# A macaron layer on one core: a prologue run half by half, one factor for two norms, and a last mixture run tile by tile

## The chip, the cores and the metric

The kernel runs on one core of a Trainium2 chip. The metric is device time in microseconds (us) of one execution. Three runs of the kernel before gave 1709.81, 1709.00 and 1709.72 us, a median of 1709.72 us. One more execution was profiled; all rows come from it.

## The reference, cut to what matters

`x` is 2 batches of 512 tokens with 512 features (1024 tokens, eight token tiles of 128).

```
x = x + 0.5 * ffn(layernorm(x))
x = x + mixer(layernorm(x))
x = x + 0.5 * ffn(layernorm(x))

ffn(x):   scores = 8 * softmax(x @ Wr.T + br)              # 8 experts
          low    = x @ A.T                                 # 8 experts of rank 16
          return 2 * sum over experts of (low @ B * score)
mixer(x): h = x * rsqrt(mean(x*x) + 1e-5) * norm_w         # a second norm, straight after the first
          gate, hidBC, dt = split(h @ in_proj.T)           # 8192, 8192 + 2*1024, 128 columns
          hid, B, C = split(silu(causal_conv(hidBC)))
          dt = softplus(dt + dt_bias);  hid_dt = hid * dt
          A_cs = cumsum(-exp(A_log) * dt) in chunks of 128 tokens
          y = (C B^T * exp(segsum)) hid_dt + C states(hid_dt, exp(A_cs)) + D * hid
          y = groupnorm(y * silu(gate)) * gnorm_w          # 8 groups
          return x + y @ out_proj.T                        # x: the layer-normed input of the mixer
```

So the mixer's own residual is its layer-normed input, and the whole stage gives `x + layernorm(x) + y @ out_proj.T`.

## The kernel before, in words

**Layout.** Tokens lie on partitions in the residual `XR` (eight tiles of 128 x 512) and, transposed, in `HTh` and `HTl`: the mixer's input `h` as a sum of two fp32r parts, because a product is made of three fp32r products (hi·hi, hi·lo, lo·hi; `project`, L441). "hi" parts are copies on ScalarE (`hi`, `split_hi`), "lo" parts are differences on VectorE (`lo`, `split_lo`).

**Stages.** Every engine has its own program in an order written out by hand, tied to the others by semaphores:

1. The prologue (0 to about 100 us). `stats`, `variance`, `normed` (VectorE, with a `pow` to -0.5 on GpSimd, `ln_factor`) make the layer norm of x. `ffn(0)` runs the first mixture: TensorE transposes a tile and makes `low` (136 columns: 128 low-rank ones and 8 logits), VectorE does the softmax in two halves of four tiles, TensorE multiplies by B (L481), VectorE adds into `XR` (L1007). Then the second layer norm (`normed(1, ·)`), its squares with a sum on ScalarE (L719), the mixer norm's factor (`mean_sq`, GpSimd `pow`), the product with `norm_w` (L1060), transposes and the split into `HTh`, `HTl` (L723, L1066). GpSimd adds the normed tiles into the residual (L1303). Then the first projections: `dt` for both batches, the first group's B and C, and the first hidden tile (`first`). The `dt` chain follows on all 1024 tokens at once: bias, Abs, Exp, Ln (a table load), maximum and sum, product with -exp(A_log), the running sum (L1098), the decay to the chunk's end (L756).
2. The scratch in DRAM. The running sums are written to `cs_d`; the decays of the chunks (`dtS[6]`) are written in four small transfers to `last_d` (L364) and read back for all partitions as `chunk_decays` (`EL`, L371). ScalarE and VectorE both wait for `last_in`, the landing of `EL`, ahead of the loop.
3. The loop: 8 groups of 8 channel tiles, about 17 us each. TensorE projects the next hidden tile and this tile's gate, makes scores times values (L577), chunk states (L554) and what states give (L584). VectorE does the causal convolution (L1025), which frees the PSUM bank the gate's projection needs. The state update (L1166) is what reads `EL`.
4. A tail after each group: `share(m, hf)` multiplies token tile m of the group by 2 x 4 tiles of `out_proj` (L607, 12 matmuls per half). ScalarE makes the hi part (`share_hi`, L788), VectorE the lo part (`share_lo`, L1121), then `add(m)` scales by the group's rms factor and adds to `XR` (L1210).
5. The last tail also takes the statistics of the third layer norm, and after it comes `ffn(1)`: the second mixture on all eight tiles, and each tile's rows are sent out as they are done.

SyncE issues every transfer, in the order of its program, and waits in between.

## Time and profile before

| what | value |
|---|---|
| median of three runs | 1709.72 us |
| the profiled execution, own time | 1709.04 us |
| its span (first to last instruction) | 1707.1 us |
| outside the span | 1.94 us |
| instructions | 35845 |
| VectorE busy | 1233.5 us, 72% |
| ScalarE busy | 1093.5 us, 64% |
| GpSimd busy | 851.7 us, 50% |

Starts of instructions are given in us from the span's start. The span is the profiled execution without what lies around it; it is 2.6 us below the median of the runs, so a sum made on the trace is carried over by these 2.6 us. "x4" in a row is a group of four instructions; the second number is the time from the first's start to the last's end. In brackets stands how long the engine was idle before and what ended that.

### The profile page before, as it was taken

Reading aid. Unit: us, or ns where it says so; the run is one execution under the profiler, and the core shown is the slowest. Engines: PE = TensorE matmul, PEld = TensorE weight load, DVE = VectorE, ACT = ScalarE, POOL = GpSimd, SP = SyncE. Lnnn points to the kernel's source line nnn. Section 1 sums busy time; section 2 is a strip of 40 time slices with the busy share of each in tenths; the row PEclk is TensorE's granted clock in tenths of the full one; section 3 lists DMA queues with packets and bytes.
Section 4 is the critical chain, followed back from the end, with each engine's and each line's share of the span. In section 5 each row is a group of like instructions: output and inputs, shape, how many; then the busy total and the mean of one; then the engine's idle time right before and its main releaser. Section 6 shows DMA issues by size and latency. Waiting matters only on the chain.

```text
span 1707.1 us, 35845 instructions
## 1 busy us (share of the span) xinstructions
PE 1629.1 (95%) x9728; PEld 1347.9 (79%) x9728; DVE 1233.5 (72%) x2301; ACT 1093.5 (64%) x2138; POOL 851.7 (50%) x557
## 2 busy tenths in 40 slices
PE   5779999999999999999999999999999999999998
PEld 3668878888788888888788887888888887888776
DVE  7658874788748885588747887488856887478855
ACT  2468862788438882588628884488726885378822
POOL 1327671477506763277614765067632776157720
PEclk9789999999999999999999999999999999999999
DMA  2044420344114440234204440144302442043301
GB/s 106 19 137 126 132 84 13 115 131 130 43 44 126 141 120 13 90 114 147 68 12 125 130 136 27 53 130 129 120 12 90 120 141 68 12 142 114 117 13 50
DMA packets 72536, 155.31 MB, mean 91 GB/s; under 512 B 9376, under 2 KB 25888, under 8 KB 72480
## 3 DMA queue, kind: packets, MB, share of 16 engines
q1 hardware_dynamic: 72480, 154.75, 29.4%
q14 instruction: 44, 0.36, 0.1%
q8 instruction: 12, 0.20, 0.0%
HBM read 152.09 MB, written 2.62 MB: 91 GB/s over the span
## 4 chain that ended last, share of the span: by engine, by line
PE 58%; DVE 26%; issue 9%; ACT 3%; DVEq 2%; DMA 1%; POOL 1%; ACTq 0%; SPq 0%; POOLq 0%
PE psP L441 24%; PE psD L607 17%; DVE hidT L1025 13%; PE psD L577 6%; PE psX L584 4%; DVE scores L1137 4%; DVE hid_dt L1147 3%; PE psX L533 1%; DVE C_T L1025 1%; DVE yg_split L1121 1%; PE psX L625 1%; PE psD L481 1%; PE psR L449 1%; ACT scores L812 1%; PE psP L471 1%
## 5 line engine op out<-in xcount | busy, mean ns | idle before, releaser
L441 PE MATMUL psP<-hT_hi,wt_gate 128*128 128x512 f32 x1024 | 350.9, 404 | 17.4 <-DVE hidT L1025 17.4
L441 PE MATMUL psP<-hT_hi,wt_hid 128*128 128x512 f32 x1024 | 349.9, 403 | 1.5 <-DVE wt_hid L954 1.5
L607 PE MATMUL psD<-wo_hi,yg_split 128*128 128x512 f32 x1024 | 324.6, 392 | 13.6 <-DVE yg_split L1121 6.9
L812 ACT ACTIVATE scores<-scores,neg_cs_tok 128x128 f32<-128x128 f32 x1024 | 319.0, 389 | 0.8
L1025 DVE SCALAR_TENSOR_TENSOR hidT<-psP,conv_w,hidT 128x511 f32<-128x511 f32 (+2 forms) x384 | 286.8, 747 | 27.4 <-ACT hidT L671 4.1
L1320 POOL TENSOR_SCALAR_AFFINE_SELECT scores<-cs_rows 128x1024 f32<-128x1024 f32 x128 | 140.6, 1122 | 286.6 <-PE psD L577 236.0
L1342 POOL TENSOR_TENSOR hid_dt_decay<-hid_dt,decay_tok 128x384 f32<-128x384 f32 x128 | 104.5, 835 | 336.5 <-DVE hid_dt L1147 297.5
L441 PEld LDWEIGHTS psP<-hT_hi,wt_gate 128*128 128x128 f32 x1024 | 193.3, 189 | 81.7 <-DVE hidT L1025 43.7
L788 ACT ACTIVATE yg_split<-yg 128x512 fp32r<-128x512 f32 x128 | 80.4, 629 | 263.1 <-PE psD L607 209.8
L607 PEld LDWEIGHTS psD<-wo_hi,yg_split 128*128 128x128 f32 x1024 | 192.2, 188 | 59.1 <-issue 11.4
L441 PEld LDWEIGHTS psP<-hT_hi,wt_hid 128*128 128x128 f32 x1024 | 192.5, 188 | 39.8 <-issue 1.9
L441 PE MATMUL psP<-hT_lo,wt_gate 128*128 128x512 f32 x512 | 201.1, 393 | 0.0
L441 PE MATMUL psP<-hT_lo,wt_hid 128*128 128x512 f32 x512 | 199.7, 390 | 0.0
L607 PE MATMUL psD<-wo_lo,yg_split 128*128 128x512 f32 x512 | 199.4, 390 | 0.0
L1121 DVE TENSOR_TENSOR yg_split<-yg,yg_split 128x512 fp32r<-128x512 f32 x128 | 106.9, 836 | 122.7 <-ACT yg_split L788 122.7
L1137 DVE TENSOR_TENSOR scores<-scores,psR 128x512 f32<-128x512 f32 x256 | 163.3, 679 | 1.4 <-ACT scores L812 1.4
L913 POOL TENSOR_TENSOR yg<-yg,decay_in 128x768 f32 (+1 forms) x63 | 137.1, 2176 | 47.7 <-DVE decay_in L1191 39.8
L1313 POOL TENSOR_TENSOR sum_sq<-sum_sq,yg_squared 128x1024 f32<-128x1024 f32 x64 | 156.3, 2443 | 5.0
L1147 DVE TENSOR_TENSOR hid_dt<-psX,dt_tok 128x512 f32<-128x512 f32 x128 | 83.1, 686 | 104.1 <-PE psX L533 102.8
L922 POOL TENSOR_TENSOR yg<-yg,silu_gate 128x1024 f32 (+1 forms) x63 | 150.3, 2386 | 1.0
L671 ACT ACTIVATE hidT<-psP,conv_b,conv_w 128x512 f32<-128x512 f32 x128 | 98.4, 769 | 76.9 <-PE psP L441 60.6
L812 ACT ACT_TABLE_LOAD x64 | 82.1, 1283 | 83.5 <-POOL scores L1320 83.4
(156 smaller groups left out, 2838.5 us busy)
## 6 DMA issues: line engine op xcount, KB each, us to landing
cs_rows<-running_sums SPq DMA_DIRECT2D x128, 512.0 KB, 5.5
decay_rows<-running_sums SPq DMA_DIRECT2D x128, 192.0 KB, 3.3
raw_hid<-in_in_proj_t SPq DMA_DIRECT2D x66, 256.0 KB, 2.6
raw_gate<-in_in_proj_t SPq DMA_DIRECT2D x64, 256.0 KB, 5.8
wo_raw<-in_out_proj_t SPq DMA_DIRECT2D x64, 256.0 KB, 2.9
residual<-in_x SPq DMA_DIRECT2D x2, 1024.0 KB, 6.6
raw_b<-in_in_proj_t SPq DMA_DIRECT2D x8, 256.0 KB, 2.7
raw_c<-in_in_proj_t SPq DMA_DIRECT2D x8, 256.0 KB, 2.8
```

The source lines that it names most:

```text
L441: last = pe.matmul(dst, w, h[:, a, cols], start=(n == 0), stop=(n == 3 * KD - 1))
L607: mm = pe.matmul(psD[:, m % 2], y, w[:, kt], start=(hf == 0 and n == 0), stop=(hf == 1 and n == 11))
L812: last_i = act.activation(LM[:, h, b, c], LM[:, h, b, c], ACT.Exp, bias=nct[:, k, bass.ds(2 * t + h, 1)])
L913: e.tensor_tensor(y4[:, :, 1:NCH], y4[:, :, 1:NCH], E[:, :, 1:NCH], ALU.add).then_inc(y_step, 1)
L922: e.tensor_tensor(y, y, sg[:], ALU.mult).then_inc(y_step, 1)
L1025: dve.scalar_tensor_tensor(out=dst[:, d:S], in0=src[:, 0:S - d], scalar=cw[:, bass.ds(ct, 1), TAPS - 1 - d], in1=dst[:, d:S], op0=ALU.mult ...
L1121: dve.tensor_tensor(YS[:, hf, 1], YG[:, 4 * hf:4 * hf + 4, m * P:(m + 1) * P], YS[:, hf, 0].bitcast(F32), ALU.subtract).then_inc(ys_ok, 1)
L1137: dve.tensor_tensor(LM[:, h, b], LM[:, h, b], psR[:, b].rearrange("p (c i) -> p c i", c=NCH), ALU.mult).then_inc(m_ok[h], 1)
L1147: dve.tensor_tensor(by_head(HC[:, ch]), by_head(psX[:, b].rearrange("p (c i) -> p c i", c=NCH)), dtk[:, ch, bass.ds(2 * t, 2)].unsqueeze(3 ...
L1313: pool.tensor_tensor(SQ[:], SQ[:], YQ[:], ALU.add).then_inc(y_step, 1)
L1320: pool.affine_select(out=LM[:, h].rearrange("p b c i -> p (b c) i"), in_=CSB[:, h], compare_op=ALU.is_ge, fill=EXP_MASKED, base=0, pattern ...
L1342: pool.tensor_tensor(by_head(XD[:, b]), by_head(HC[:, ch]), dck[:, ch, bass.ds(2 * t, 2)].unsqueeze(3).to_broadcast([P, NCH - 1, 2, HP]), ...
```

## The change

**Prologue.**

- `dtS[6]` moves to the place of `silu_gate` and is set at the very start.
- Layer norms are made on ScalarE, as one Identity with a scale and a bias per token (`shifted`): `XR * rs + nb`, with `nb = -mean * rs` from VectorE (`ln_shift`). Norm and transposed copy alternate tile by tile.
- The mean square of a layer-normed row is var / (var + eps). So both norms in a row are one factor, `((1 + eps) var + eps*eps)^-0.5`: the squares (L719) and the second round of `pow` go. GpSimd makes both factors in one `pow` of 2 x 4 columns, `ln_factor(3, 2, ...)`.
- The residual becomes `XR * (1 + rs) + nb` on ScalarE (`residual`) in place of the eight additions on GpSimd (L1303).
- `low` stays in PSUM, two tiles to a bank; the eight copies (L964) go. Four transposed tiles are kept, not two.
- The order is written out, so that the second half of the tokens lies behind the first: `h` of tiles 0 to 3 is made, then `dt`, the first hidden tile, B and C of batch 0 are projected while `h` of tiles 4 to 7 is made, then batch 1's. The `dt` chain (Abs, Exp, Ln, product, running sum, decay) is done for each batch.
- The lo parts of the first weights are made on GpSimd (`first_lo`), ahead of `ln_factor(3, ...)` in its program, one more (`raw_h`, second) after `ln_factor(4, ...)`.
- In the first group the B transposes come ahead of the C·B products.

**Scratch.** SyncE writes the running sums in two halves, issues both `cs_rows` reads as soon as they are down, and only then writes the chunks' decays; `EL` is read ahead of `decay_rows`. ScalarE waits ahead of the loop for the writes alone; VectorE's wait for `last_in` moves into the tile, to just ahead of the state update.

**Last tail.** `ffn(1)` is gone. The second mixture is cut into single tiles and woven into the shares: step 2m comes after `share(m, 0)`, step 2m + 1 after `share(m, 1)`, and six steps on TensorE (seven on the others) come after the last share.

```
 # SyncE
-            sp.wait_ge(cs_ok, 1)
-            sp.dma_start(cs_d, dtS[4][:]).then_inc(scratch_out, 16)
-            sp.wait_ge(dt_act, 5)
+            for b in range(NB):
+                sp.wait_ge(cs_ok, b + 1)
+                sp.dma_start(cs_d[:, b * S:(b + 1) * S], dtS[4][:, b * S:(b + 1) * S]).then_inc(scratch_out, 16)
+            sp.wait_ge(scratch_out, 16 * NB)
+            sp.wait_ge(h_ok, NT)
+            cs_rows(0, 0)
+            cs_rows(0, 1)
+            sp.wait_ge(dt_act, 7)
             ... (four writes to last_d)
-            sp.wait_ge(scratch_out, 16 * (1 + 2 * NB))
-            sp.wait_ge(h_ok, NT)
-            cs_rows(0, 0)
-            cs_rows(0, 1)
-            decay_rows(0)
+            sp.wait_ge(scratch_out, 16 * 3 * NB)
             sp.dma_start(EL...).then_inc(last_in, 16)
+            decay_rows(0)

 # ScalarE, ahead of the loop
-            act.wait_ge(last_in, 16)
-            act.wait_ge(scratch_out, 16 * (1 + 2 * NB))
+            act.wait_ge(scratch_out, 16 * 3 * NB)

 # VectorE
-            dve.wait_ge(last_in, 16)          # ahead of the loop
                 dve.tensor_copy(ST[:, :, 0], psX[:, :, 0:P]).then_inc(st_step, 1)
+                dve.wait_ge(last_in, 16)      # in the tile

 # TensorE, first projections (old order: dt0 bc00 dt1 bc01, bc10 bc11, h0 h1, all after h of eight tiles)
+            first("dt0"); first("h0"); first("bc00"); h_first(4); h_first(5)
+            first("bc10"); h_first(6); h_first(7)
+            first("dt1"); first("bc01"); first("bc11"); first("h1")

 # ScalarE, middle of the prologue (new)
+            residual(0..3); exp(negA); dt_exp(0); mixer_normed(4), (5); h_turned(4); mixer_normed(6)
+            h_turned(5); mixer_normed(7); hid_taps(0); h_turned(6), (7); dt_log(0)
+            first_taps(0, 0); first_taps(1, 0); residual(4..7); hi(raw_g); dt_exp(1); dt_log(1)
+            first_taps(0, 1); decay_to_end(0); first_taps(1, 1); hid_taps(1); decay_to_end(1)

 # VectorE, same stretch (new)
+            mixer_argument(1); dt_biased(0); mixer_shift(1); weighted/h_lo (4..7)
+            hid_conv_first(0); bc_conv_first(0, 0); running_sums(0); dt_biased(1); bc_conv_first(1, 0)
+            running_sums(1); bc_conv_first(0, 1); bc_conv_first(1, 1); hid_conv_first(1)

 # GpSimd (new)
+            first_lo(raw_d); first_lo(raw_h, 1); first_lo(raw_f[0]); first_lo(raw_f[1])
+            ln_factor(3, 2, slice(0, 4)); ln_factor(4, 2, slice(4, 8)); first_lo(raw_h, 2)

 # last tail, mixture(step); a tile j takes part at step 2j + lag
+  TensorE: lag 7 product with B, 6 transpose of the scored tile, 4 low product, 3 transposes
+  ScalarE: share_hi first; lag 6 copy, 4 exp, 3 copy of the transposes, 2 shifted(XH)
+  VectorE: share_lo first; lag 1 add, stats, aggregate, argument, (GpSimd pow), ln_shift
+           lag 4 softmax and scored; lag 7 add into XR
```

## Rows read from the trace of the kernel before

**Rows 1.** The page: busy time of each engine; then the group of the convolution.

```profile
PE 1629.1 (95%) x9728; PEld 1347.9 (79%) x9728; DVE 1233.5 (72%) x2301; ACT 1093.5 (64%) x2138; POOL 851.7 (50%) x557
...
L1025 DVE SCALAR_TENSOR_TENSOR hidT<-psP,conv_w,hidT 128x511 f32<-128x511 f32 (+2 forms) x384 | 286.8, 747 | 27.4 <-ACT hidT L671 4.1
```

**Rows 2.** Stretches: each engine's busy us, then granted clock, DMA share, GB/s.

```profile
40.00:60.00 20.00, 7.50 (x29) 5.50 (x30) 17.39 (x32) 9.30 (x23) 14.24 (x10) 0.52 0.04 13
100.00:120.00 20.00, 15.50 (x72) 12.24 (x73) 11.19 (x23) 14.65 (x29) 3.29 (x4) 0.91 0.58 162
```

**Rows 3.** Waits, 88 to 125 us: who waited for whom, us, times, longest.

```profile
ACT yg L796 <- DMA chunk_decays<-chunk_decay: 9.9, 1, 9.9
PE psP L441 <- DVE hidT L1025: 4.4, 1, 4.4
```

**Rows 4.** The chain that ended last: start, us, what; the first two projections.

```profile
60.90 4.66 PE psP L441 x12
65.56 2.76 PE psD L441 x12
```

**Rows 5.** Timeline, 36 to 124 us: start, us, engine, line, operation, count.

```profile
36.78 1.01 POOL L1283 TENSOR_TENSOR ln_factor<-ln_var,minus_half 128x4 f32<-128x4 f32 x1 [21.81 <-DVE ln_var L944]
...
74.41 1.28 ACT L749 ACT_TABLE_LOAD   x1
...
79.03 2.29 DVE L1098 TENSOR_TENSOR_SCAN dt_step<-dt_step,dt_step 128x1024 f32<-128x1024 f32 x1
...
80.03 1.28 ACT L756 ACT_TABLE_LOAD   x1
...
85.36 1.07 ACT L766 ACTIVATE dt_tok<-psR 128x512 f32<-128x512 f32 x2
...
89.26 1.28 ACT L734 ACT_TABLE_LOAD   x1
...
93.69 0.61 ACT L681 ACTIVATE wt_hid<-raw_hid 128x512 fp32r<-128x512 f32 x1
...
99.77 0.49 PE L441 MATMUL psP<-hT_hi,wt_hid 128*128 128x512 f32 x1 [1.49 <-DVE wt_hid L954]
...
109.01 0.76 ACT L671 ACTIVATE hidT<-psP,conv_b,conv_w 128x512 f32<-128x512 f32 x1
...
112.55 0.72 PE L441 MATMUL psP<-hT_hi,wt_gate 128*128 128x512 f32 x1 [4.41 <-DVE hidT L1025]
...
123.08 0.48 PE L441 MATMUL psP<-hT_hi,wt_hid 128*128 128x512 f32 x1
```

**Rows 6.** Groups by line, 0 to 110 us: busy us, mean ns, idle before.

```profile
L1303 POOL TENSOR_TENSOR residual<-residual,normed_first 128x512 f32<-128x512 f32 x8 | 12.5, 1591 | 0.0
```

**Rows 7.** Timeline of the last tail, 1640 to 1680 us.

```profile
1640.67 0.49 PE L607 MATMUL psD<-wo_hi,yg_split 128*128 128x512 f32 x1
...
1662.78 0.63 ACT L788 ACTIVATE yg_split<-yg 128x512 fp32r<-128x512 f32 x1 [2.09 <-PE psD L607]
...
1664.05 0.69 DVE L937 BATCH_NORM_STATS2 bn_st<-residual 128x6 f32<-128x512 f32 x1
...
1679.10 0.75 DVE L1210 SCALAR_TENSOR_TENSOR residual<-psD,rms_factor,residual 128x512 f32<-128x512 f32 x1 [3.48 <-PE psD L607]
```

**Rows 8.** Timeline of the second mixture, 1687 to 1704 us.

```profile
1687.41 0.60 PE L431 MATMUL psR<-ident,normed_second 128*128 128x128 f32 x4
...
1688.78 0.60 PE L431 MATMUL psR<-ident,normed_second 128*128 128x128 f32 x4
...
1693.29 0.19 DVE L971 TENSOR_TENSOR logits<-low,br_rows 128x32 f32<-128x32 f32 x1
...
1694.73 3.89 PE L481 MATMUL psD<-B_mix_T,low_scored_T 128*128 128x512 f32 x8 [1.43 <-ACT low_scored_T L705]
1694.88 0.90 DVE L986 TENSOR_TENSOR low_scored<-low,score 128x128 f32<-128x128 f32 x4
...
1703.67 0.69 DVE L1007 TENSOR_TENSOR residual<-residual,psD 128x512 f32<-128x512 f32 x1 [0.17 <-PE psD L481]
```

More of the change, by code:

```diff
@@ L721, in _, with shifted, x_normed, x_turned @@
-            for k in range(NT):
+            def shifted(dst, k, part, made):
+                return act.activation(dst, XR[:, k], ACT.Identity, scale=rs[:, part, k:k + 1],
+                                      bias=nb[:, part, k:k + 1]).then_inc(made, 1)
+            def x_normed(k):
+                act.wait_ge(nb_ok, k // 4 + 1)
+                shifted(MX[0].XH[:, k], k, 0, x1_ok)
+            def x_turned(k):
+                full(act, f"xT0{k}")
+                if k >= 4:
+                    full(act, f"low0{(k - 4) // 2}")
+                act.activation(flat(MX[0].TT[:, k % 4]), bank(f"xT0{k}"), ACT.Copy).then_inc(free_sem(f"xT0{k}"), 1)
@@ new lines, in decay_to_end @@
+            def decay_to_end(b):
+                act.wait_ge(cs_ok, b + 1)
+                for k in range(NCH * b, NCH * (b + 1)):
+                    e = act.activation(dtS[5][:, k * P:(k + 1) * P], dtS[4][:, k * P:(k + 1) * P], ACT.Exp,
+                                       scale=-1.0, bias=dtS[4][:, (k + 1) * P - 1:(k + 1) * P])
+                e.then_inc(dc_ok, 1)
+            x_normed(0)
+            x_normed(1)
+            x_turned(0)
+            x_normed(2)
+            x_turned(1)
@@ new lines, in _ @@
+            for q in range(2):
+                act.wait_ge((rawb_in, rawc_in)[q], 16)
+                hi(raw_f[q], WTf[q], wtb_hi)
+            mixer_normed(0)
+            mixer_normed(1)
+            h_turned(0)
+            mixer_normed(2)
+            h_turned(1)
+            mixer_normed(3)
+            h_turned(2)
+            h_turned(3)
+            for k in range(4):
+                residual(k)
+            act.wait_ge(tab_in, 16 * 6)
+            act.activation(negA[:], negA[:], ACT.Exp).then_inc(a_exp, 1)
@@ new lines, in _ @@
+            dt_exp(0)
+            mixer_normed(4)
+            mixer_normed(5)
+            h_turned(4)
+            mixer_normed(6)
+            h_turned(5)
+            mixer_normed(7)
+            hid_taps(0)
+            h_turned(6)
+            h_turned(7)
+            dt_log(0)
+            first_taps(0, 0)
+            first_taps(1, 0)
+            for k in range(4, NT):
+                residual(k)
+            act.wait_ge(rawg_in, 16)
+            hi(raw_g, WTg, wtg_hi)
+            dt_exp(1)
@@ L884, in tail @@
                 share_hi(g, 0, 1, last)
+                if last:
+                    share_hi(g, 1, 0, last)
+                    for step in range(1, 2 * NT + 7):
+                        if step + 2 < 2 * NT:
+                            share_hi(g, (step + 2) // 2, step % 2, last)
+                        mixture(step)
+                    return
                 if not last:
@@ L1223, in tail @@
                 share_lo(g, 0, 1)
+                if last:
+                    share_lo(g, 1, 0)
+                    for step in range(1, 2 * NT + 7):
+                        if step + 2 < 2 * NT:
+                            share_lo(g, (step + 2) // 2, step % 2)
+                        if step == 1:
+                            mean_squares()
+                            dve.wait_ge(r_ok, g + 1)
+                        mixture(step, add, added)
+                    return
                 if not last:
```

726 lines of the change are left out of this document (433 added, 293 removed).

## The prediction

> **What bounds the kernel now.** I read the page's first part first: TensorE is busy for 95% of the span [rows 1], and the change leaves all its large products alone. So only the ends can give anything: about 123 us before the second channel tile starts, and the last tail with the second mixture. The stretches show how open the prologue is: from 40 to 60 us TensorE works 7.5 of 20 us at a mean granted clock of 0.52, about its lower level of 1.2 GHz, and from 100 to 120 us still 15.5 of 20 [rows 2]. The waits name the largest hole: ScalarE stood 9.9 us at its first instruction of the loop (L796) until the chunk decays had landed, and TensorE then stood 4.4 us at the first gate, for the convolution behind ScalarE's tap [rows 3]. Last I read the timeline for when each station is reached [rows 5] and the end for what the last 66 us are made of [rows 7, 8]. There TensorE works without a gap through the shares (1640.7 to 1679.1), and the second mixture follows with the last addition at 1703.67, ending at 1704.36. The last landing ends the span at 1707.1, 2.7 us later.
>
> **Prologue up to the first `dt` projection.** Now 60.9 us [rows 4]. The new order as far as I can lay it out with durations of the trace: each tile costs ScalarE a `shifted` and a copy. A `shifted` has a scale and a bias from memory; the nearest row with both is the tap, 0.76 us, the nearest without is a copy, 0.61 us [rows 5]. I take 0.78 (bounds 0.61 and 0.85). With the copy of 0.60 that is 1.38 us per tile, just the pace that TensorE keeps in the mixture now (1687.41 to 1688.78, 1.37 us [rows 8]). So the mixture itself isn't made faster; its halves overlap. The first half's softmax is through at about 23 us, its products with B at 31, the second half's `scored` at 33.7, and the statistics of tiles 0 to 3 at 35.9, about where the `pow` of before starts (36.78 [rows 5]).
>
> Then the `pow` is late: GpSimd must first make the lo parts of B and C's weights, whose hi parts ScalarE makes only after its second `scored` (about 36 us). No row has such a subtraction on GpSimd; the nearest is its addition of 512 columns, 1.59 us [rows 6], the lower bound is VectorE's time for that size, 0.69 us. I take 1.2 each, so 38.1 instead of 36.0, a wait of 2.1 us that sits on the path (0.3 to 3). The `pow` of 8 columns, 1.0 to 1.65 us, I take at 1.6: 39.7. What is saved behind it is sure: the squares, their `mean_sq` and the second `pow` are gone (in the old trace `h` starts 11 us after the first `pow`), and the eight GpSimd additions, 12.5 us beside VectorE's `h` [rows 6], are now four `residual` on ScalarE per half, where they have cover. `h` of tiles 0 to 3 then takes four rounds of `shifted`, product, transposes at the low clock, copy, lo, 2.6 us each: 50.3. `dt0` starts there, 10.6 us ahead of now. After 5 us without matmuls TensorE will be at its lower level again, so I take 4.66 us for it, as now, and 2.76 for each after it [rows 4].
>
> **From there to the loop.** The lead melts, since TensorE's later halves wait in line: h0, bc00, two tiles of `h`, bc10, two tiles of `h` give `dt1` at 66.7. VectorE comes out of `h` at the same time and has 2.3 (hid convolution, three steps of 0.75 [rows 1]) + 2.3 (B) + 2.5 (running sum of batch 0: half the scan's 2.29 and two steps) + 0.8 (bias) ahead of it: the second half's bias is ready at 74.6. ScalarE from there: Abs 0.6, Exp 0.6, Ln 0.6 and two table loads of 1.28 [rows 5] to 79.0; the running sum is ready at 81.5, against 81.3 now (79.03 + 2.29 [rows 5]). So ten microseconds of lead are gone by that station. ScalarE goes on: tap, table load, decay (0), two taps, decay (1), to 85.4, exactly when it begins its copies of `dt_tok` now (85.36). The six copies take 3.9 us (to 89.26 [rows 5]) with TensorE warm; now TensorE comes from a rest and every 8 transposes cost 1 us, so I take 5.4: 90.8. Table load, four and two Silus, the copy of the weights: 96.0, where now it is 94.3 (93.69 + 0.61). Two things on TensorE's side are better: the lo part of that weight is on GpSimd at once, and the B transposes come first. The first `hid_next(0)` starts at 98.8, against 99.77.
>
> The Trainium skill ("ScalarE: Activation LUTs", What ACT_TABLE_LOAD costs) puts a switch at about 2.66 us, a load of 1.28 and a drain of 1.38. Here 1.29 us pass from the load's start at 74.41 to the next instruction's, so by the page two more switches would cost 2.8 us more than my sum has. The same page's section on table sets has Exp and Ln in one set, one load for both; this trace loads again for the Exp at 80.03 after the Ln's load at 74.41 [rows 5], so I count by the trace; by the page the order Ln, Exp, Ln, Exp would save up to 3.8 us of loads.
>
> **The wait that goes.** Now ScalarE is ready at 94.3 and starts at 104.2 [rows 3, 5]. New: it waits for the scratch writes only. They are issued at 85.4, now 83.9, and took until 92.8 to land; with the 1 MB of `cs_rows` ahead of them I take 95 (93 to 98). So ScalarE starts at 96.0, 8.2 us earlier. Now from that start the tap's start (109.01) is 4.8 us, TensorE's gate 8.3 us, the second tile (123.08) 18.9 us later [rows 5]. New, `hid_next(0)` at 98.8 puts hid_dt at 104.0, the first convolution at 106.3, the second, after two score products, at 109.9, gate(1) and what follows 6.2 us after that: second tile at 116.1. `EL` lands at about 105, ahead of the state update at about 112, which has the cover of two convolutions; it would have to be 7 us later to show. The prologue gives 123.1 - 116.1 = **7.0 us** (4 to 10: the lower end if the writes land at 98 and the GpSimd parts cost 1.6 each, the upper if TensorE's clock doesn't drop and `h` goes at 2 us a round).
>
> In the loop the wait for `last_in` is one more per tile on VectorE, satisfied, in a place where VectorE waits for its own write anyway: 0 (at 0.05 us in 63 tiles, 3 at most).
>
> **The last tail.** TensorE's work isn't made less, it is moved between shares that had no gap. Per tile: transposes and low product 1.37 us [rows 8], one transpose group 0.12, product with B 0.9 (3.89 over four tiles with waits in it is 0.97 [rows 8]). Up to the end of share (7, 1) six tiles have the first, five the second, four the third: 8.2 + 0.6 + 3.6 = 12.4 us. Two idle times: at tile 0 the chain add, statistics, aggregate, argument, `pow`, shift, `shifted` ends 0.8 us after the share, at tile 1 `shifted` stands behind the Exp of tile 0 and its table load, 1.4 us. So share (7, 1) ends at 1640.7 + 38.4 + 12.4 + 2.2 = 1693.7, now 1679.1 [rows 7].
>
> In the middle TensorE takes 5.48 + 2.39 = 7.9 us a tile. VectorE, from the share's end: 0.7 wait for ScalarE's hi part, lo 0.69, add 0.75, statistics 0.69 [rows 7], aggregate and argument 0.45, `pow` 1.1 (1.01 [rows 5]), shift 0.2, add of the mixture 0.69, lo 0.69, softmax and `scored` 2.1: 8.1 of which 0.7 are wait. So 7.4 against 7.9; it is just covered. The softmax: 1.59 us from logits (1693.29) to `scored` (1694.88) with the Exp in it, then 0.29 and the step that frees [rows 8].
>
> After share (7, 1) tile 7 has its whole chain before it, alone: add to shift 3.3, an add 0.7, softmax of tile 6 up to its Exp 0.9, `shifted` 0.8, transposes 0.65, copy 0.65, low product 1.15, softmax 2.15, transpose and copy 0.6, product with B 1.2, add 0.7 = 12.8. The last add ends at 1706.5, now at 1704.36 (1703.67 + 0.69). The tail **costs 2.1 us** (-0.5 if the idle times don't show, 5 if the small steps need more than 0.22 us each).
>
> **Sum.** 1707.1 - 7.0 + 2.1 = 1702.2 of span; with 1.9 outside it 1704.1 against the profiled 1709.04, a difference of -4.9, and from the median 1709.7 - 4.9 = **1704.8**.
>
> **Rivals.**
> - *Both ends go well.* TensorE keeps its upper level through `h` and the transposes (each 8 at 0.5 us), GpSimd's lo parts take 0.8: 3 us more from the prologue, and the tail is even. 1700. For it: in the tail clock and pace are steady. Against: after 4.4 us of rest at 112.5 the next matmul runs at half pace.
> - *The wait changes its name.* The four small writes stand behind 1 MB of reads on the same rings, and ScalarE, later than now by its loads, waits for them to 99 or 100; or the first half's lead is lost earlier. Prologue -3.5, tail +2.5: 1708.7. For it: the running sum comes no earlier than now. Against: TensorE's own station (98.8) covers 2 us of such a delay.
> - *Slower: VectorE becomes the tail's bound.* It has 7.4 us a tile against 7.9. The mixture's steps of 128x8 and 128x1 stand in a chain of some ten dependent ones, each waiting for the one before. If they, with `pow` and Exp, take 2.0 us more than I have from rows of four tiles, VectorE needs 9.4 a tile: six tiles late by 1.5 each and 2.0 more in the last chain are 11 us, so 1716. It decides from 7.9 us of work a tile; from 8.6 the whole gain is gone (six times 0.7, and 0.7 to 1.2 at the end). Against it: the steps of four tiles stand 0.22 us apart, and one tile can't need more than four.
>
> **How the numbers follow.** About 0.2% (3.4 us) is what a measurement tells here from no change. Forecast 0.50 (1702 to 1707.5: 0.42 below 1706.3, 0.08 within), both ends well 0.17 (faster), the wait that changes its name 0.22 (0.19 within, 0.03 just slower), VectorE bound 0.11 (0.10 slower, 0.01 within). Faster 0.59, same 0.28, slower 0.13. The range for 8 in 10 leaves a tenth of each end: 1699.8 to 1710.5.
>
> **What would show it.** Right: ScalarE's first instruction of the loop at about 96 us and no wait for the chunk decays; the running sum of batch 1 at 81 to 82; the `pow` of the mixer's norm at 38 behind GpSimd's subtractions; the second tile at 116; in the tail shares with mixture steps between them and TensorE without gaps from the third tile on, share (7, 1) ending near 1687 in the new span (1693.7 less 7.0), and 12.8 us to the last add. Wrong: gaps in front of the shares with VectorE as releaser (third rival), L796 waiting for DMA past 98 (second), a second tile before 113 (first), or another length of the 63 tiles in between.

## The result, and the profile after

The changed kernel takes **1695.49 us** (median of four runs, 1692.91 to 1698.17), the kernel before 1709.76 (1709.0 to 1711.21): a ratio of 0.9915, 95% interval 0.99 to 0.9929. It is faster by 14.3 us. The forecast was 4.9 us, 1704.8, with a range from 1699.8 to 1710.5: the direction was right, the size and the range were wrong.

The profiled run of the changed kernel is the fastest of its four (1692.91, span 1691.0), so the two profiles differ by 16.1 us and the medians by 14.3. The page gives the first hint that something happened that the forecast doesn't have; each line is an engine's busy time and count, or a group by line with its busy time, mean and idle time ahead ([rows 1] of before):

```profile
PE 1625.8 (96%) x9728; PEld 1344.6 (80%) x9728; DVE 1228.7 (73%) x2327; ACT 1115.4 (66%) x2171; POOL 849.3 (50%) x558
...
q14 instruction: 15, 0.12, 0.0%
...
L1203 DVE SCALAR_TENSOR_TENSOR hidT<-psP,conv_w,hidT 128x511 f32<-128x511 f32 x378 | 282.6, 748 | 23.5 <-DVE hidT L1203 1.2
```

The busy times of TensorE and VectorE fell by 3 to 5 us only; the rest of the 16.1 is idle time that went. The second line is a DMA queue that brings instructions: packets, MB and share. On the page of the kernel before it reads

```profile
q14 instruction: 44, 0.36, 0.1%
```

More than this I had not looked at there. Three stretches hold the whole difference, with TensorE's first weight load for the second tile (`hid_next`) and for the first output share of the last tail as their borders, 0.03 us ahead of the product's row:

| stretch | before | after | difference | forecast |
|---|---|---|---|---|
| span's start to second tile | 123.05 | 111.75 | -11.3 | -7.0 |
| second tile to first share of the last tail | 1507.05 | 1503.13 | -3.9 | 0 |
| first share to the end | 76.98 | 76.12 | -0.9 | +2.1 |

**Prologue.** Timeline of the changed kernel: start, us, engine, line, operation, count ([rows 4, 5] of before):

```profile
38.03 1.63 POOL L1519 TENSOR_TENSOR ln_factor<-ln_argument,minus_half 128x8 f32<-128x8 f32 x1
...
49.11 0.68 PE L444 MATMUL psP<-hT_hi,wt_dt 128*128 128x512 f32 x1
...
70.70 0.73 DVE L1214 TENSOR_SCALAR dt_step<-psP,dt_bias 128x512 f32<-128x512 f32 x1
...
72.11 1.28 ACT L814 ACT_TABLE_LOAD   x1
73.41 0.63 ACT L814 ACTIVATE dt_step<-dt_step 128x512 f32<-128x512 f32 x1
74.06 1.28 ACT L819 ACT_TABLE_LOAD   x1
...
76.67 1.28 ACT L824 ACT_TABLE_LOAD   x1
...
77.26 1.23 DVE L1225 TENSOR_TENSOR_SCAN dt_step<-dt_step,dt_step 128x512 f32<-128x512 f32 x1
...
81.74 1.06 ACT L895 ACTIVATE dt_tok<-psR 128x512 f32<-128x512 f32 x2
...
86.92 1.28 ACT L799 ACT_TABLE_LOAD   x1
...
91.35 0.61 ACT L751 ACTIVATE wt_hid<-raw_hid 128x512 fp32r<-128x512 f32 x1
...
94.30 0.47 PE L444 MATMUL psP<-hT_hi,wt_hid 128*128 128x512 f32 x1
...
98.61 0.76 ACT L741 ACTIVATE hidT<-psP,conv_b,conv_w 128x512 f32<-128x512 f32 x1
...
102.16 0.50 PE L444 MATMUL psP<-hT_hi,wt_gate 128*128 128x512 f32 x1
...
111.78 0.48 PE L444 MATMUL psP<-hT_hi,wt_hid 128*128 128x512 f32 x1
```

The reader sees here that every station is reached, in the forecast's order, and all of them from `dt` on earlier than it said. The waits from 88 to 112 us (who waited for whom: us, times, longest; [rows 3] of before) show that of the 9.9 us only 1.0 is left, now for the scratch writes (0.9 to 2.3 us in the later profiles of kernels with this prologue and the wait inside the loop), and TensorE's 4.4 us at the gate are 0.4:

```profile
ACT yg L924 <- DMA chunk_decay<-dt_step: 1.0, 1, 1.0
...
PE psP L444 <- DVE hidT L1203: 0.4, 1, 0.4
```

The stretches that answer [rows 2]: from 40 to 60 us TensorE now works 17.4 of 20 us and its mean granted clock is 0.83, not 7.5 us and 0.52.

```profile
40.00:60.00 20.00, 17.43 (x71) 12.65 (x72) 13.37 (x28) 12.57 (x21) 1.64 (x1) 0.83 0.00 0
100.00:120.00 20.00, 19.59 (x131) 16.44 (x130) 17.11 (x33) 16.45 (x35) 8.24 (x7) 1.00 0.56 185
```

**Last tail.** Timeline of the changed kernel, the start of share (1, 0), tile 7's addition, its shift, ScalarE's Exp for tile 6 and normalising of tile 7, the last addition ([rows 7, 8] of before):

```profile
1625.42 0.49 PE L675 MATMUL psD<-wo_hi,yg_split 128*128 128x512 f32 x1
...
1676.71 0.75 DVE L1452 SCALAR_TENSOR_TENSOR residual<-psD,rms_factor,residual 128x512 f32<-128x512 f32 x1 [0.85 <-PE psD L675]
...
1679.25 0.16 DVE L1104 SCALAR_TENSOR_TENSOR ln_shift<-ln_factor,bn_ag 128x1 f32<-128x1 f32 x1 [0.66 <-POOL ln_factor L1519]
...
1680.52 0.21 ACT L1005 ACTIVATE score_exp<-logits 128x8 f32<-128x8 f32 x1 [1.75 <-DVE logits L1126]
1680.63 0.80 ACT L755 ACTIVATE normed_second<-residual,ln_shift,ln_factor 128x512 f32<-128x512 f32 x1
...
1687.88 0.69 DVE L1435 TENSOR_TENSOR residual<-residual,psX 128x512 f32<-128x512 f32 x1 [1.32 <-PE psX L639]
```

From the start of share (1, 0) to the end of the last share, where the last addition of a share starts (1676.7), there are 51.3 us, and TensorE has no idle time among them; the forecast had 53.0 with 2.2 us idle.

### The profile page after: what moved, and what is told of

It is laid out like the page before. It is cut to its first block, busy times and chain, and to the rows that moved or that the text cites. A ratio compares the mean times of both kernels' runs of the same rounds, so it can differ in the third digit from the quotient of the medians.

```text
span 1691.0 us, 36173 instructions
## 1 busy us (share of the span) xinstructions
PE 1625.8 (96%) x9728; PEld 1344.6 (80%) x9728; DVE 1228.7 (73%) x2327; ACT 1115.4 (66%) x2171; POOL 849.3 (50%) x558
## 4 chain that ended last, share of the span: by engine, by line
PE 62%; DVE 25%; issue 9%; DVEq 1%; ACT 1%; POOL 1%; DMA 0%; POOLq 0%; ACTq 0%
PE psP L444 25%; PE psD L675 18%; DVE hidT L1203 14%; PE psD L616 6%; PE psX L623 5%; DVE scores L1343 4%; PE psX L572 3%; DVE hid_dt L1353 2%; DVE C_T L1203 1%; DVE yg_split L1327 1%; PE psX L693 1%; PE psR L452 1%; PE psP L466 1%; PE psR L434 1%; DVE yg L1394 1%
## 5 line engine op out<-in xcount | busy, mean ns | idle before, releaser
L444 PE MATMUL psP<-hT_hi,wt_hid 128*128 128x512 f32 x1008 | 344.8, 403 | 0.0
L1203 DVE SCALAR_TENSOR_TENSOR hidT<-psP,conv_w,hidT 128x511 f32<-128x511 f32 x378 | 282.6, 748 | 23.5 <-DVE hidT L1203 1.2
L1073 POOL TENSOR_TENSOR yg<-yg,decay_in 128x768 f32 (+1 forms) x63 | 141.7, 2250 | 42.3 <-DVE decay_in L1398 39.2
```

Of the source, the lines that this page charges most:

```text
L444: last = pe.matmul(dst, w, h[:, a, cols], start=(n == 0), stop=(n == 3 * KD - 1))
L1073: e.tensor_tensor(y4[:, :, 1:NCH], y4[:, :, 1:NCH], E[:, :, 1:NCH], ALU.add).then_inc(y_step, 1)
L1203: dve.scalar_tensor_tensor(out=dst[:, d:S], in0=src[:, 0:S - d], scalar=cw[:, bass.ds(ct, 1), TAPS - 1 - d], in1=dst[:, d:S], op0=ALU.mult ...
```

## The experiments

All are timed against the kernel before; the changed kernel's own ratio is 0.9915, and 0.9919 when it was run again (below). A ratio step of 0.0006 is 1 us, the intervals are about 2 us to each side, so the profiles' stretches decide where the times alone can't.

**The moved wait, alone on the kernel before, and put back in the changed kernel.**

```diff
  (before, ScalarE ahead of the loop)
- act.wait_ge(last_in, 16)
  act.wait_ge(scratch_out, 16 * (1 + 2 * NB))
  (VectorE: the wait ahead of the loop removed; in the tile, behind the copy to ST[:, :, 0])
+ dve.wait_ge(last_in, 16)
```

> The kernel before, with one edit of the change alone: ScalarE and VectorE no longer wait for the chunk decays ahead of the loop; VectorE waits for them in the tile, behind the copy of the first chunk's states. Theory 1 (the wait of 9.9 us that the trace of before shows ahead of ScalarE's first instruction of the loop stood on the path): -5 us, about 1704.8, with the second tile starting near 118 instead of 123.1. Rival (the wait only hides the landing of the running sums' rows or TensorE's own chain behind it, and changes its name): 0 to -1.5 us, second tile at 121.5 to 123.

> The changed kernel with the waits for the chunk decays put back ahead of the loop on ScalarE and VectorE. Theory 1 (the moved wait is worth in the changed kernel about what it was worth in the kernel before, where moving it alone gave 6.1 us): +3 to +6 us, 1698.5 to 1701.5. Theory 2 (in the changed kernel the decays are read back ahead of the 1 MB of running sums' rows' second part, and land some 1.5 to 2.5 us behind the point at which ScalarE starts): +1.5 to +2.5 us, about 1697.5.

Measured: 1704.41 against 1710.49, ratio 0.996 (0.9949 to 0.9972), second tile at 116.96, not 123.05: **-6.1 us** for a wait of 9.9, theory 1. Put back in the changed kernel: 1699.96, ratio 0.9935 (0.9922 to 0.9949), second tile at 118.72, where kernels with the same prologue and the same start of `dt` (50.8 to 51.0) have 113.7 to 114.2: **+4.5 to 5.1 us**, theory 1 again. The waits of that kernel, 88 to 125 us:

```profile
ACT yg L925 <- DMA chunk_decays<-chunk_decay: 6.1, 1, 6.1
DVE wt_gate L1113 <- DMA chunk_decays<-chunk_decay: 5.6, 1, 5.6
...
PE psP L444 <- DVE hidT L1204: 4.2, 1, 4.2
```

The 4.2 us of TensorE at the gate are back beside the wait, as in [rows 3]. So some 5 to 6 of the prologue's 11.3 us are this one wait; the rest, some 5 to 7, is the new order, and 1.9 to 2.5 of that only in executions like the profiled one, whose `dt` starts at 49.1 (see TensorE's clock, below). With the wait put back outside the loop the groups of eight tiles take 197.8 us (the last 197.4), as with it inside: inside it costs nothing, as forecast.

**The loop's 3.9 us.** The change touches no instruction of the loop but that wait. Group by group, the seven groups from one second tile to the next took 198.3 to 198.5 us each (the last 197.6) and now 197.7 to 197.8 (197.4), 0.5 of it in each group's first tile (17.56 against 17.07 us in the third group) and 0.2 in the last tile with the tail (78.3 against 78.1). VectorE's timeline at the start of such a tile in the kernel before:

```profile
304.36 0.75 DVE L1210 SCALAR_TENSOR_TENSOR residual<-psD,rms_factor,residual 128x512 f32<-128x512 f32 x1 [4.08 <-PE psD L607]
307.57 0.69 DVE L954 TENSOR_TENSOR wt_gate<-raw_gate,wt_gate 128x512 fp32r<-128x512 f32 x1 [2.46 <-issue]
```

and in the changed kernel:

```profile
292.87 0.75 DVE L1452 SCALAR_TENSOR_TENSOR residual<-psD,rms_factor,residual 128x512 f32<-128x512 f32 x1 [4.08 <-PE psD L675]
293.53 0.68 DVE L1112 TENSOR_TENSOR wt_gate<-raw_gate,wt_gate 128x512 fp32r<-128x512 f32 x1
```

VectorE stood 2.46 us with "issue" as what ended it: it waited for nothing that the profile shows. The outer loop runs seven times and the eighth group is written out behind it, and the hole stands at each of the six turns back to the loop's start, 2.2 to 2.5 us, 14.0 in all, and not ahead of the eighth group. The packets of the instruction queue stand there too. Between 240 and 1480 us, which are those six turns, the kernel before has

```profile
q14 instruction: 32, 0.26, 0.1%
```

some five a turn, and the changed kernel has none. This made the theory that VectorE's own code was fetched anew at each turn of the outer loop, and that this depends on where the loop lies in its code. Tested by moving it, with memsets of one column behind VectorE's first instruction:

```diff
  dve.memset(mx[:], 0.0).then_inc(ys_ok, 1)
+ for n in range(105):        # 23 in the changed kernel
+     dve.memset((lg, pw)[n // 64][:, n % 64 // 8, n % 8:n % 8 + 1], 0.0)
```

> The kernel before, with 105 memsets of one column each put first in VectorE's program, so that its loop lies where the changed kernel's lies, counted in instructions modulo 128 (the changed kernel has 23 fewer instructions of VectorE ahead of the loop). They take 65 ns each, some 6.8 us, beside the wait for x that ends at 6.3 us, so the prologue may lose 0.5 to 2 us. Theory F (the idle 2.5 us of VectorE at the first tile of every group is an instruction fetch that depends on where the loop lies in VectorE's code): the seven groups each get about 0.6 us shorter, 198.5 to 197.9 us, 4 us in all, and the time is 1706 to 1708; the second row of instruction packets (44 of 8 KB before) falls to about 15. Rival (the hole has another engine's code or the prologue's order as its cause): groups stay at 198.5 us and the time is 1710 to 1712.

> The changed kernel with 23 memsets of one column put first in VectorE's program, which moves its loop to where it lay in the kernel before. 1.5 us of VectorE, beside the wait for x. Theory F: the idle 2.5 us come back at the first tile of each group, groups of 198.4 instead of 197.8 us, +4 us, 1699.5, and the instruction packets of 8 KB rise from 15 to about 44. Rival: no difference, 1695.5.

Measured, kernel before with 105: 1707.53, ratio 0.9984 (0.9974 to 0.9994), though its prologue is 0.6 us longer; groups of 197.8 us, the loop's stretch 1503.0 instead of 1507.05; no hole. Its page:

```profile
q14 instruction: 14, 0.11, 0.0%
```

Measured, changed kernel with 23: 1698.66, ratio 0.9934 (0.9917 to 0.995); groups of 198.2 to 198.5 us, the loop's stretch 1506.24 instead of 1503.13; and the packets and the hole are back,

```profile
q14 instruction: 45, 0.37, 0.1%
```

on its page, and in its timeline of VectorE

```profile
298.17 0.69 DVE L1112 TENSOR_TENSOR wt_gate<-raw_gate,wt_gate 128x512 fp32r<-128x512 f32 x1 [2.32 <-issue]
```

Theory F holds in both directions: **3 to 4 us of the gain come from having 23 fewer VectorE instructions ahead of the loop**, whatever they did. The sum of the seven groups says it without the last tile, whose length differs by up to 1.6 us between profiles: 1388.2 us before and 1384.1 with 105 memsets, 1384.0 in the changed kernel and 1387.1 with 23. The medians alone wouldn't show it in the changed kernel: 1698.66 lies 1.9 us above the later median of the changed kernel, within the intervals. The kernel before fetched 29 more packets than the changed one. The Trainium skill ("Advanced Engine Details and Errata", ISA Cache) tells of a cache of two lines of 16 KB, 256 instructions each. This queue's packets are 8 KB (0.36 MB in 44), so the line size doesn't show in them. That the loop's position matters is what these runs show; why it does isn't settled here.

**The tail, alone.** The changed kernel's prologue and loop with the old last tail: layer norm in halves on VectorE, softmax in halves behind the last share.

```diff
- for step in range(1, 2 * NT + 7): ... mixture(step)
+ the shares, then the second mixture as in the kernel before (its ffn(1)), on all engines
```

> The changed kernel with the old last tail: the second mixture's layer norm in two halves on VectorE and its softmax in halves behind the last share, as in the kernel before. It measures the tail's part by itself. By my forecast's station sum the new tail costs 2.1 us, so this one would be faster, 1693.4. By the stretches of the two traces (from the first share of the last tail to the end 77.0 us before, 76.1 after) it is slower, 1696.4. A difference of more than 2 us to that side (1697.5 or more) would say that the new tail also gives something that the stretches hide.

Measured: 1698.12, ratio 0.9925 (0.9909 to 0.9942), 1.4 to 2.6 us slower than the changed kernel's two medians, with intervals that overlap; from the first share to the end 78.67 us. The times alone don't settle the sign. The stretch is 77.0 to 79.65 in the four profiles of the old tail and 76.1 to 78.9 in those of the new as it is, and it goes with TensorE's clock, so profiles with the same mean granted clock in the 20 us behind the first share have to be compared. This kernel, then the changed kernel again (below):

```profile
1619.00:1639.00 20.00, 17.03 (x75) 13.88 (x76) 11.60 (x12) 3.04 (x5) 7.13 (x4) 0.91 0.09 28
```

```profile
1617.00:1637.00 20.00, 16.99 (x77) 13.55 (x76) 12.19 (x16) 4.46 (x7) 7.68 (x5) 0.91 0.09 27
```

| mean clock | old tail | new tail |
|---|---|---|
| 1.00 | 76.98 | 76.12 |
| 0.91 | 78.67 | 77.5 to 77.7 (five profiles) |
| 0.83 | 79.64, 79.65 | 78.84, 78.91 |

At each level the new tail is 0.7 to 1.2 us shorter: the forecast's sign for the tail is refuted.

**GpSimd's order** (`ln_factor(3, ...)` ahead of the two `first_lo(raw_f[q], ...)`).

> The changed kernel, GpSimd alone in another order: it raises the layer norm's factor of tiles 0 to 3 to the power ahead of the two subtractions of B's and C's first weights, not behind them. In the changed kernel's trace VectorE has the argument ready at 35.2 and the power starts at 38.0, behind the subtractions (2.5 us at 35.6). Theory P (my forecast's step: those 2.9 us stand on the path of the first rounds of h): the first projection of dt starts 2 to 3 us earlier, at 46 to 47 instead of 49.1, and 2 to 3 us of it are left at the second tile: 1692.5 to 1693.5. Rival (the second half's own path, from the last addition at 49.1 on, sets dt's second projection and with it everything behind): under 0.7 us, 1695.

Measured: 1693.75, ratio 0.9906 (0.9893 to 0.9919). The power now starts when its argument is there:

```profile
34.83 1.64 POOL L1519 TENSOR_TENSOR ln_factor<-ln_argument,minus_half 128x8 f32<-128x8 f32 x1 [3.24 <-DVE ln_argument L1109]
36.43 2.48 POOL L1525 TENSOR_TENSOR wt_bc_first<-raw_bc_first,wt_bc_first 128x512 fp32r<-128x512 f32 x2
```

`dt` starts at 48.64 and the second tile at 111.15. Against the changed kernel's own profiles (49.1, and 111.75 and 112.28) that is 0.5 us earlier at `dt`, not 2 to 3, and 0.6 to 1.1 at the second tile; against the other profiles with this prologue as it was (50.8 to 51.0 and 113.7 to 114.2) 2.1 to 2.4 and 2.5 to 3.1. These differ in TensorE's clock too, 0.81 on average from 34 to 52 us here, 0.66 and 0.53 there, so this run doesn't tell theory P from its rival. The pair with the clock at its upper level throughout does better: of the two kernels with 3 and 4 unused products below, which differ ahead of `dt` in this order alone, the one with this order has the power 2.5 us earlier (35.19, not 37.67) and `dt` 0.7 us earlier (47.28, not 47.94). Most of the wait for GpSimd was not on the path there. The time, 1.7 us below the changed kernel's first median, is within the intervals.

**Table loads drawn into idle time.**

```diff
+ act.activation(pe_[:, 0, 0:1], pe_[:, 0, 0:1], ACT.Exp)
  dt_exp(1)
...
+ act.activation(negA[:], negA[:], ACT.Silu)     # ahead of the six copies
+ act.activation(negA[:], negA[:], ACT.Exp)      # ahead of the wait for the scratch writes
```

> The changed kernel with three activations of one column added on ScalarE, whose results are not used: an Exp ahead of the second batch's Abs and Exp, a Silu ahead of the six copies of dt, sums and decays by token, an Exp ahead of the wait for the scratch writes. Each draws a table load of 1.28 us to where ScalarE idles (1.9 us at 69.6, 1.7 us in four pieces from 81.7 on, 0.9 us at 94.1) and away from 72.1, 86.9 and 95.0. Theory A (from 70 to 93 us the path runs through ScalarE): -1.3 at the first, -0.8 at the second, -0.5 at the third, second tile about 2.5 us earlier, 1693. Rival (VectorE's convolutions and TensorE's transposes at the lower clock set it): under 0.7 us.

Measured: 1695.4, ratio 0.9907 (0.9895 to 0.992), second tile at 112.93. The first load is worth what was expected: the second running sum starts at 77.86, not 79.0 to 79.4 as in the other kernels whose `dt` starts at 50.8 to 51.0. Then the gain runs into the next wait; ScalarE's timeline:

```profile
92.68 1.28 ACT L909 ACT_TABLE_LOAD   x1
93.97 0.20 ACT L909 ACTIVATE neg_A<-neg_A 128x1 f32<-128x1 f32 x1
95.10 1.28 ACT L927 ACT_TABLE_LOAD   x1 [0.93 <-DMA chunk_decay<-dt_step]
96.40 1.15 ACT L927 ACTIVATE yg<-hidT,D_col 128x1024 f32<-128x1024 f32 x1
```

ScalarE waits 0.93 us for the scratch writes, and a table is loaded once more ahead of the loop's first instruction, a Copy that has no load in the changed kernel; there the load stands ahead of the Exp behind it (94.96). The trace doesn't say which table a load brings. 0.7 to 1.3 us of 2.5 are left at the second tile.

**ScalarE's order in the second mixture** (normalising ahead of the Exp in each step).

> The changed kernel; in each step of the second mixture ScalarE normalises the new tile ahead of the Exp of the tile two back, not behind it. In the changed kernel's trace tile 7's shift is ready at 1679.4 and ScalarE starts on it at 1680.6, behind that Exp, which waits for VectorE. Theory: the last chain gets 1.1 to 1.2 us shorter, 1694.3. Rival: VectorE's softmax of tile 6, which ends at the same time as the transposes of tile 7 begin, then sets the end of the chain, and the gain is 0.3 us or less.

Measured: 1695.5, ratio 0.9912 (0.9899 to 0.9925). ScalarE starts to normalise tile 7 2.8 us behind the last share's end, not 4.0, and the last addition starts at +10.8, not +11.2: of 1.2 us 0.4 are left. The median is the changed kernel's (1695.49). What is late next is not the softmax that I named; the timeline of TensorE in this kernel:

```profile
1685.38 1.10 PE L639 MATMUL psX<-B_mix_T,low_scored_T 128*128 128x512 f32 x2 [0.31 <-DVE residual L1435]
...
1686.31 0.60 PE L434 MATMUL psR<-ident,normed_second 128*128 128x128 f32 x4
```

Tile 7's transposes stand behind a product with B in TensorE's order, and that product waits for the bank that VectorE's addition frees.

**TensorE's clock.** The profiles of kernels with the new prologue fall in two kinds. In the stretch from 34 to 52 us the page after has a mean granted clock of 0.66 and `dt` at 49.1, another (the ScalarE order above) 0.53 and `dt` at 51.0; the lines are of these two in this order:

```profile
34.00:52.00 18.00, 13.56 (x38) 7.10 (x37) 12.62 (x31) 9.84 (x16) 4.76 (x4) 0.66 0.00 2
```

```profile
34.00:52.00 18.00, 13.16 (x32) 6.94 (x33) 12.40 (x27) 8.90 (x15) 4.09 (x3) 0.53 0.05 14
```

Ahead of both TensorE idles 2.87 us (until 33.2 and 34.1) and then works at its lower level, 1.2 GHz: the four products with B take 3.78 us, where they take 1.88 at the upper level. In the first kind the clock is at its upper level from 39 to 43 us and again from 49.6 or 49.9, in the second only from 51.2 to 51.8 on. The changed kernel's two profiles are of the first kind; what decides the kind is open. Unused products were put in the idle stretches, first too many, then fitting:

```diff
  ffn_first(3)
+ fill_in(6)        # then 3
  scored_first(1); ffn_first(4); ffn_first(5)
+ fill_in(8)        # then 4
  h_first(0)
```

> The changed kernel with 14 matrix products added on TensorE, whose results are not used (128x512, into a bank that nobody holds): 6 ahead of the transposes of the second scored half, where it idles 2.9 us, and 8 ahead of the first transposes of h, where it idles 2.7 us. In four of the five profiles of kernels with this prologue TensorE's granted clock is at the lower level from 34 to 51 us and dt's first projection starts at 50.7 to 51.0; in one it is high again at 39 to 43, and dt starts at 49.1. Theory C (the idle of 2.9 us at 30.3 lets the clock fall, and the low stretch costs about 2 us of the path): the clock stays at the higher level, dt starts at 48.5 to 49.2 in every run, second tile at 111.3 to 111.8 instead of 113.7, 2 us off the median: 1693.5. Rival (the path of these 15 us is VectorE's and ScalarE's rounds, and TensorE's clock only moves its idle time): 0 to +0.5 us.

> The changed kernel with 7 unused products on TensorE, 3 (2.6 us, in an idle stretch of 2.9) ahead of the transposes of the second scored half and 4 (3.5 us) ahead of the first transposes of h. With 6 and 8 of them the clock stayed at the higher level throughout, the four products behind the transposes took 1.98 instead of 3.78 us, and dt's first projection came 5.9 us behind the end of the first added eight's... it came at 53.3 although 6.3 us more were added than fit. Theory C (the low stretch from 34 to 51 us costs the path about 2 us): dt starts at 48.5 to 49.2, second tile at 111.3 to 112, 1693.5 to 1694.5. Rival (VectorE's and ScalarE's rounds hide it): 50.5 to 51, second tile at 113.7, 1695.5 or more.

Measured with 6 and 8: 1698.88, ratio 0.9933 (0.992 to 0.9947), slower by 2.1 to 3.4 us than the changed kernel's two medians. I had taken 0.43 us a product; each is two records of that pace, 0.88 us, and the 12.3 us of them overfilled the 5.6 us of idle time by 6.7:

```profile
31.49 5.31 PE L494 MATMUL psP<-B_mix_T,low_scored_T 128*128 128x512 f32 x12
...
39.75 7.03 PE L494 MATMUL psP<-B_mix_T,low_scored_T 128*128 128x512 f32 x16
```

Measured with 3 and 4: 1694.97, ratio 0.9907 (0.9894 to 0.9921); `dt` at 47.9 and the second tile at 110.67, and the clock at its upper level, 2.4 GHz, throughout:

```profile
34.00:52.00 18.00, 13.58 (x50) 7.87 (x51) 13.33 (x34) 10.00 (x17) 5.73 (x4) 1.00 0.01 4
```

The stations bear theory C out: 3.0 to 3.6 us at the second tile against the slower kind of profile, 1.1 to 1.6 against the quicker. Its time is 0.5 to 1.8 us below the changed kernel's medians, which the intervals don't tell apart.

**The same in the last tile and tail** (11 unused products ahead of the last tile's chunk states, 11 ahead of share (0, 1)), **and the changed kernel again.**

```diff
  hid_tok(1)
+ if last: 11 times pe.matmul(psP[:, 0], WTg[:, 0, 0], HTh[:, 0, 0:S], ...)
  chunk_states(0)
...
  share(0, 0)
+ if last: 11 times pe.matmul(psP[:, 0], WOh[:, 0, 0:P], WOh[:, 0], ...)
  share(0, 1)
```

> The changed kernel with 22 products added on TensorE, unused: 11 in the last tile ahead of its chunk states (idle 2.8 us) and 11 ahead of the second half share of the last tail (idle 3.0 us). In the profiles at hand the granted clock falls to the lower level behind these two idle stretches in some (share 0 to the last share 62.8 to 64.2 us) and behind neither or one in others (61.4 us). Theory C: the clock stays high, the stretch from the first to the last share is 61.4 us in every run, the last tile's gate projection loses its 2 us at the lower clock; 2 to 3 us off the median: 1693. Rival: added products delay what waits behind them by up to 1 us each and the clock falls elsewhere: 1695 to 1697.

> The changed kernel as it is, again, on the same chip as its three variants. Its first profile showed the second tile at 111.75 and the time 1692.9, the lowest of four runs; variants with the same prologue showed 113.7 to 114.2. Theory: those were the rule and the first profile the exception, so this profile shows the second tile at 113.7 and the median is 1695 to 1696. Rival: 111.75 is the rule, and 1693.

Measured: 1693.0, ratio 0.9898 (0.9883 to 0.9914), against 1696.76 (1692.16 to 1698.35), ratio 0.9919 (0.9905 to 0.9932) for the changed kernel again. The stretch from 1600 to 1640 us in the filled kernel, then in the changed kernel again:

```profile
1600.00:1640.00 40.00, 38.87 (x229) 32.14 (x226) 28.04 (x54) 17.94 (x36) 20.89 (x14) 1.00 0.09 28
```

```profile
1600.00:1640.00 40.00, 34.23 (x180) 28.29 (x181) 24.79 (x44) 16.12 (x32) 19.45 (x13) 0.87 0.06 19
```

From the first product of the first share to the start of the last product of the last it is 61.5 us with the fill and 63.0 without, but also 61.4 in the changed kernel's first profile, where the clock stayed up by itself: the fill gives what that execution had anyway; theory C. The runs of the filled kernel also lie within 2.6 us (1691.9 to 1694.5), those of the changed kernel within 6.2. The repeated profile showed the second tile at 112.28 and `dt` at 49.1, so the quicker kind of prologue is no exception (two profiles of the changed kernel itself), and my expectation of 113.7 missed; the median is 1696.8 all the same.

**All together:** GpSimd's order, the table loads, ScalarE's order, and the fills of prologue (6 and 8, then 3 and 4) and tail.

> The changed kernel with all of these: GpSimd's power ahead of its two subtractions, the three early table loads, ScalarE's normalising ahead of the Exp in the second mixture, and the added products in the prologue and in the last tail. If the parts add: -2.5 (order, with the clock's part of it) -1 (table loads) -0.4 (last chain) -0.5 (clock in the prologue beside the order) -2 (last tail): about 1689 and a ratio to the kernel before of 0.988. If the waits overlap: 1691 to 1692.

> The changed kernel with GpSimd's power ahead of its two subtractions, the three early table loads, ScalarE's normalising ahead of the Exp in the second mixture, 7 unused products in the prologue (3 and 4) and 22 in the last tile and tail. With 6 and 8 in the prologue it took 1693.6 with dt's first projection at 52.5 and 60.9 us from there to the second tile. If the parts add, dt starts at 47 to 48.7, second tile at 108 to 109.5, stretch from the first share to the end 75.7: 1688 to 1689.5. If the added products in the prologue still delay what waits behind them: 1691 to 1692.

Measured: 1693.64, ratio 0.9905 (0.989 to 0.9921) with the overfilled prologue, which took back what the rest gave (`dt` at 52.5). With 3 and 4 products: **1689.16** (1687.46 to 1689.67), ratio **0.9876** (0.9861 to 0.9891), `dt` at 47.3, second tile at 108.12, first share to the end 75.66. Time and stations are where they were expected if the parts add, and this is 6 to 8 us faster than the changed kernel and 21.7 faster than the kernel before on the same chip (1710.86).

## Why the prediction was wrong

**The loop at 0: the step that failed outright.** The forecast asked only what the moved wait costs inside the loop. That the code ahead of the loop gets shorter, and that VectorE stood 2.2 to 2.5 us "issue" at six group starts of the kernel before (14.0 us), was in the trace and not in the sum. It gives -3.9, some 40% of the miss of 9.4 us between the medians. "Another length of the 63 tiles in between" stood among the forecast's own signs of being wrong, but with no cause and no price.

**The prologue, -7.0, measured -11.3 (-8.8 to -9.4 where `dt` starts near 51.0).** Some 2 us of this miss are thus luck, the kind of execution that was profiled. The steps up to the power are hit closely: the subtractions on GpSimd 1.25 us (1.2 taken), the power at 38.0 (38.1) and done at 39.7 (39.7), `dt` at 49.1 or 51.0 (50.3). Then three terms were mis-sized:
- *`dt0` at the lower clock, 4.66 us.* It took 2.6 to 3.0 us in all profiles of the new prologue: in the kernel before, TensorE works 0.9 to 1.7 of each 2 us from 48 to 60, at the lower level throughout; in the changed one it works 1.8 to 2.0 of each 2 us from 48 on, and the clock is up within 0.9 us of `dt`'s start. From `dt`'s start until the second half's bias is ready the forecast has 24.3 us, measured 22.3 (71.43).
- *`hid_next(0)` 2.8 us behind ScalarE's weights.* 94.3 - 92.0 = 2.3; from there to the second tile 17.5, forecast 17.3.
- *The start itself*, 1.2 us early in the quicker kind of profile, 0.7 late in the other.

From the bias to the running sum it took 7.1 us (forecast 6.9), from there to the copies 3.2 (3.9), the copies 5.2 (5.4), the table load, Silus and weights 5.0 (5.2). The sum to the weights: -1.2 - 2.0 + 0.2 - 0.7 - 0.2 - 0.2 = -4.1 (forecast 96.0, measured 92.0). The largest term is `dt0` at the wrong clock level.

The wait for GpSimd's subtractions, 2.1 us on the path by the forecast, was sized right and placed doubtfully: the only pair of profiles with the same clock shows 0.7 us at `dt` for a power 2.5 us earlier. How much of it was on the path at the lower level stays open.

**The wait that goes** was right in mechanism: 1.0 to 2.3 us of a wait for the scratch writes took its place, and the chunk decays, read late, showed nowhere. The rival that the wait only changes its name is refuted by both runs on it, though this rest is what stops the table loads' gain when ScalarE gets quicker.

**The tail, +2.1, measured -0.9.** TensorE's work was sized right: 7.87 us a tile (7.9), and from share (1, 0) to the last share's end 51.3, 0.5 more than the forecast has without its idle times. These, 2.2 us, are the term that failed: they did not come. ScalarE and VectorE were ready with tiles 0 and 1 in time. The last chain took 11.9 us from the last share's end, not 12.8; the power of one column takes 0.54 us, not the 1.1 taken from the row of four columns. And the span ends 2.4 us behind the last addition, not 2.7. So +2.1 + 0.5 - 2.2 - 0.9 - 0.3 gives the measured -0.9 but for rounding. The rival with VectorE as the bound did not come near: no share waits for VectorE behind the first tile.

**The range** was built around one sum per end and left no room for a stretch that the change doesn't touch. Of the rivals, "both ends go well" (1700) was the nearest and still short by the loop; its mechanism was not what happened, as TensorE was at its lower level from 32.5 to 39.3 and from 42.7 to 49.6 us and GpSimd's parts took 1.25 us, not 0.8.

On the table loads, rows first: 1.29 to 1.30 us pass from each load's start to the next instruction's (72.11 to 73.41, 62.95 to 64.24), so five loads between 62 and 88 us cost 6.5. The Trainium skill ("ScalarE: Activation LUTs", What ACT_TABLE_LOAD costs) has 2.66 with a drain; the load's own 1.28 agrees, the drain doesn't show here. The Trainium skill (same page, Table sets: the hidden batching unit) has Ln and Exp in one set. In this trace each change between them loads (72.11, 74.06, 76.67), so here the trace decides.

## What to carry to other kernels

Compare the stretches that a change does not touch, too, and look for "issue" ahead of the first instructions of a loop's turn together with the count of instruction packets: shortening or lengthening an engine's code ahead of a loop was worth some 4 us over six turns here, and a few cheap instructions ahead of it tell within one run. When stages are overlapped, ask for each which clock level TensorE will have by then, from what it does right ahead; short idle stretches ahead of a dense stage can be filled with unused products, sized from that product's row, and the fill must not be longer than the idle time. A kernel's spread between runs can be a clock level of one stage, so a stage is compared between profiles in which it has the same level.

## What the runs showed of the hardware that I had not expected

- A hole of 2.2 to 2.5 us in VectorE at each of the six turns of the outer loop and some five packets of 8 KB of code a turn come and go with 23 instructions (or 105 on the other kernel) ahead of the loop.
- With the same prologue TensorE's clock is at its upper level from 39 to 43 us and again from 49.6 or 49.9 in some executions, and only from 51.2 to 51.8 on in others; `dt` starts 1.9 us earlier in the first. In the last tail the stretch between the first and the last share differs by 1.6 to 2.8 us in the same way.
- A product of 128x512 in f32 with f32 operands is two records of 0.44 us (5.31 us for twelve) at the upper level; one of f32r operands is one record of 0.23.
- A table was loaded again ahead of the loop's first instruction, a Copy, 2.4 us after the load ahead of an added Exp.
